# Targets loaded ahead of constants, tile 0's first subtraction ahead of the bases, and products moved by a visit in a graph network kernel

**Trace summary.** The page is one execution under the profiler, slowest core; times in us unless marked ns, Lnnn a source line. Parts: engine busy times, 40 slices in busy tenths (PEclk is TensorE's granted clock), DMA queues, the critical chain, the costliest instruction groups (busy, mean ns, idle before and its releaser), DMA issues.

```text
span 2043.9 us, 30989 instructions
## 1 busy us (share of the span) xinstructions
PE 1947.7 (95%) x6507; PEld 1050.3 (51%) x6507; DVE 1408.6 (69%) x2956; ACT 1138.9 (56%) x2112; POOL 1516.5 (74%) x1616
## 2 busy tenths in 40 slices
PE   5999999999999999999999999999999999999998
PEld 3655555555555555555544444444444444444444
DVE  6677777777777777777666666666666666666665
ACT  2555555555555555555555555555555555555555
POOL 6777777777777777777677777777777777777774
PEclk9999999999999999999999999999999999999999
DMA  8888888888888888888777777777777777777784
GB/s 278 268 247 250 251 245 252 244 255 244 253 246 251 248 248 252 244 254 244 228 226 230 240 231 238 233 237 235 235 239 231 239 231 239 232 238 236 234 239 147
DMA packets 182210, 491.19 MB, mean 240 GB/s; under 512 B 47549, under 2 KB 54077, under 8 KB 181794
## 3 DMA queue, kind: packets, MB, share of 16 engines
q0 software_dynamic: 128080, 419.94, 68.8%
q1 hardware_dynamic: 54098, 70.91, 10.4%
HBM read 465.12 MB, written 25.60 MB: 240 GB/s over the span
## 4 chain that ended last, share of the span: by engine, by line
DVE 24%; DMA 23%; PE 15%; ACT 15%; issue 12%; POOL 9%; DVEq 0%; POOLq 0%; SPq 0%; ACTq 0%
DVE low L865 17%; ACT high L631 15%; DMA rows<-x,ends 13%; DMA rows<-z,ends 10%; POOL rows L393 9%; PE psH L540 5%; DVE hot L813 5%; PE psA L525 4%; PE psA L521 3%; PE psA L522 2%; DVE psH L918 2%; DVEq L864 0%; DMA drow<-dst,rowi 0%; PE psX L589 0%; PE psA L534 0%
## 5 line engine op out<-in xcount | busy, mean ns | idle before, releaser
L865 DVE TENSOR_TENSOR low<-rows,high 128x512 fp32r<-128x512 f32 x1200 | 829.3, 692 | 589.3 <-ACT high L631 589.1
L631 ACT ACTIVATE high<-rows 128x512 fp32r<-128x512 f32 x1200 | 754.9, 630 | 859.5 <-DMA rows<-x,ends 428.2
L393 POOL DMA_INDIRECT rows<-x,ends x800 | 757.6, 947 | 251.0 <-DVE low L865 131.9
L393 POOL DMA_INDIRECT rows<-z,ends x784 | 741.7, 946 | 240.6 <-DVE low L865 120.9
L521 PE MATMUL psA<-high,hot 128*125 128x512 f32 x1200 | 620.0, 517 | 37.1 <-DVE low L865 24.7
L522 PE MATMUL psA<-low,hot 128*125 128x512 f32 x1200 | 474.3, 395 | 0.0
L525 PE MATMUL psA<-rows,hot 128*125 128x512 f32 x800 | 425.5, 613 | 0.0
L521 PEld LDWEIGHTS psA<-high,hot 128*125 128x125 f32 x1200 | 222.9, 186 | 386.9 <-DVE low L865 272.4
L540 PE MATMUL psH<-w,xT 128*125 128x512 f32 x800 | 407.8, 591 | 0.0
L540 PE MATMUL psH<-w,aT 128*125 128x512 f32 x800 | 407.5, 592 | 0.0
L518 PE MATMUL psC<-ones,hot 128*125 128x2 f32 x800 | 317.3, 397 | 5.7 <-DVE low L865 0.4
(11 more groups left out here) (109 smaller groups left out, 887.9 us busy)
## 6 DMA issues: line engine op xcount, KB each, us to landing
rows<-x,ends POOLq DMA_INDIRECT x800, 3.7
rows<-z,ends POOLq DMA_INDIRECT x784, 3.8
xT<-xcol SPq DMA_DIRECT2D x50, 250.0 KB, 4.0
xs<-x SPq DMA_DIRECT2D x50, 224.0 KB
z<-zo SPq DMA_DIRECT2D x50, 224.0 KB
xs<-z SPq DMA_DIRECT2D x50, 224.0 KB
out<-zo SPq DMA_DIRECT2D x50, 224.0 KB
w<-wT SPq DMA_DIRECT2D x2, 2048.0 KB, 10.4
```

The costliest lines, as they stand in the source:

```text
L393: pool.indirect_dma_start(rows[:, c, :], None, z1[0:LATE, :] if ahead else table[L], bass.IndirectOffsetOnAxis(ap=esrc[:, c:c + 1] if ahea ...
L631: act.activation(high[:, i % PARTS, :], rows[:, c, :], ACT.Copy).then_inc(s_high, 1)
L865: v.tensor_tensor(low[:, i % PARTS, :], rows[:, c, :], high[:, i % PARTS, :].bitcast(F32), ALU.subtract).then_inc(s_low, 1)
```

**Starting point.**

| what | value |
|---|---|
| median of 3 runs | 2049.97 us (2049.17 to 2050.86) |
| the profiled execution's own time | 2045.72 us |
| its span in the profile | 2043.9 us |
| TensorE matmuls busy | 1947.7 us (95%) |
| GpSimd busy | 1516.5 us (74%), 1616 instructions |
| VectorE busy | 1408.6 us (69%) |
| ScalarE busy | 1138.9 us (56%) |
| DMA moved | 491.19 MB, mean 240 GB/s |
| mean granted TensorE clock | 0.999 |

**Task.**

```python
# layer 0
agg = segment_sum(x[src], dst, n) / maximum(cnt, 1)[:, None]
h = x @ w_self.T + agg @ w_neigh.T + bias
x = layernorm(x + relu(norm(h) * gamma + beta))
# layer 1
h = norm(x) * gamma + beta
mean = segment_sum(h[src], dst, n) / maximum(cnt, 1)[:, None]
out = relu(mean @ W_l.T + b_l + h @ W_r.T) + x
x = layernorm(x + out)
```

**Modification.** The targets are loaded in two pieces ahead of all constants, and the constants are laid out anew, so that those needed first come in the first load. Both groups of source one-hots are made after the row count, and then tile 0's first subtraction. The gather of the target rows comes after 5 gathers rather than 7. The adjacency matmuls of tile 0's chunks 0 and 1 follow visit 1. The last tile's own products lie behind visits 13, 14 and 15 (before: two behind 14, one at the start of the next period), its transposes behind 10, and every tile's transposed copy and mean products come one visit earlier. The periods and SyncE's tiles, which were hardware loops over two tiles, are written out.

```diff
-EARLY = 7
+EARLY = 5
-C_IOTA, C_ID, C_THR, C_TRI, C_ONE = 0, 128, 256, 384, 512
-C_THRC, C_BASE, C_DUMP = 640, 641, 642 + NT
+C_IOTA, C_THR, C_THRC = 0, 128, 256
+C_BASE = C_THRC + 1
+C_DUMP = C_BASE + NT + 1
...
+C_ID = C_STEP + NT + 1
+C_TRI = C_ID + 128
+C_ONE = C_TRI + 128
-LAST_OWNT, LAST_OWNC, LAST_OWN = 11, 13, (14, 14)
+LAST_OWNT, LAST_OWNC, LAST_OWN = 10, 12, (13, 14, 15)
-C_CNT, C_RCP, C_AGG, C_AGGT, C_AGGC, C_MEAN = 3, 3, 5, 5, 8, (10, 11, 12, 13)
+C_CNT, C_RCP, C_AGG, C_AGGT, C_AGGC, C_MEAN = 3, 3, 5, 5, 7, (9, 10, 11, 12)
-def over_periods(eng, period):
-    period(0, 0, 0, -1, True, False, False)
-    period(1, 1, 0, 0, True, True, False)
-    with eng.Fori(1, NT // 2 - 1) as i:
-        period(2 * i, 0, i, i - 1, True, True, True)
-        period(2 * i + 1, 1, i, i, True, True, True)
...
+def over_periods(period):
+    for t in range(NT + 2):
+        period(t, t % 2, t // 2, (t - 1) // 2, t < NT, 1 <= t <= NT, t >= 2)
# SyncE
-            sp.dma_start(cst[:, 0:128], consts[:, 0:128]).then_inc(s_count, 16)
-            sp.dma_start(dall[:, 0:ER], dst.rearrange("(p e) -> p e", p=125)).then_inc(s_dall, 16)
-            sp.dma_start(cst[:, 128:], consts[:, 128:]).then_inc(s_const, 16)
+            for first, count in PIECES:
+                sp.dma_start(dall[first:first + count, 0:ER],
+                             dst.rearrange("(p e) -> p e", p=125)[first:first + count, :]).then_inc(s_dall, 16)
+            sp.dma_start(cst[:, 0:C_ID], consts[:, 0:C_ID]).then_inc(s_count, 16)
+            sp.dma_start(cst[:, C_ID:], consts[:, C_ID:]).then_inc(s_const, 16)
...
-                with sp.Fori(1, NT // 2) as i:
+                for i in range(1, NT // 2):
# TensorE
-            pe.wait_ge(s_const, 16)
             pe.wait_ge(s_before, 1)
-            pe.matmul(psX[:, 0, 0:1], before[:, :], ones[0:125, 0:1], start=True, stop=True).then_inc(s_pcount, 1)
+            pe.matmul(psX[:, 0, 0:1], before[:, :], unit[0:125, :], start=True, stop=True).then_inc(s_pcount, 1)
...
-                    if L == 0 and is_first(t):
-                        if c == 0:
-                            pe.wait_ge(s_shot, 2 * GROUPS)
-                        for b, block in enumerate((psX[0:PN, 0, :], psH[0:PN, 1, 0:128])):
-                            pe.matmul(block, shot[:, b, c, 0:PN], hot[:, c, :], start=(c == 0), stop=(c == MAIN - 1))
+                    if L == 0 and is_first(t) and c > 1:
+                        adjacency(c)
...
+                    if L == 0 and is_first(t) and c == 1:
+                        pe.wait_ge(s_shot, 2 * GROUPS)
+                        for q in range(2):
+                            adjacency(q)
...
                     if is_last(t):
-                        places = (0, C_AGGT + 1)
+                        places = (C_AGGT + 1,)
# VectorE
-            source_hots(0)
-            v.wait_ge(s_const, 16)
-            link(v.tensor_copy(ones2[:, :], ones[:, 0:2]))
-            v.wait_ge(s_dall, 32)
+            link(v.tensor_copy(ones2[:, :], unit[:, 0:1].to_broadcast([128, 2])))
+            v.wait_ge(s_dall, 48)
...
-            source_hots(1)
+            for b in range(2):
+                source_hots(b)
+            v.wait_ge(s_high, 1)
+            v.tensor_tensor(low[:, 0, :], rows[:, 0, :], high[:, 0, :].bitcast(F32), ALU.subtract).then_inc(s_low, 1)
```

More of the change, by code:

```diff
@@ L65 @@
 C_STEP = C_EPS2 + 1
-C_ALL = C_STEP + NT + 1
+C_ID = C_STEP + NT + 1
+C_TRI = C_ID + 128
+C_ONE = C_TRI + 128
+C_ALL = C_ONE + 128
 def constants(np):
@@ L320, in load_rows @@
                     if L == 0:
-                        hold(sp, s_u, t - 1, s_tick)
                         hold(sp, s_h, t - 1, s_tick)
                         sp.dma_start(xT[:, k, :, :], xcol[bass.ds(t, 1), :, :, :].rearrange("t p q m -> p (t q) m")).then_inc(s_xc[k], 16)
+                        hold(sp, s_u, t - 1, s_tick)
                     else:
@@ L453, in _ @@
             pe.matmul(psH[0:1, 0, 0:1], firstc[:, :], unit[:, :], start=True, stop=True).then_inc(s_pfirst, 1)
+            pe.wait_ge(s_before, 1)
+            pe.matmul(psX[:, 0, 0:1], before[:, :], unit[0:125, :], start=True, stop=True).then_inc(s_pcount, 1)
+            pe.wait_ge(s_falls, 1)
+            pe.matmul(psX[0:1, 0, 0:1], falls[:, :], unit[0:125, :], start=True, stop=True).then_inc(s_pfalls, 1)
             pe.wait_ge(s_const, 16)
-            pe.wait_ge(s_before, 1)
-            pe.matmul(psX[:, 0, 0:1], before[:, :], ones[0:125, 0:1], start=True, stop=True).then_inc(s_pcount, 1)
-            pe.wait_ge(s_falls, 1)
-            pe.matmul(psX[0:1, 0, 0:1], falls[:, :], ones[0:125, 0:1], start=True, stop=True).then_inc(s_pfalls, 1)
             pe.wait_ge(s_startc, 1)
@@ L478, in _, with adjacency @@
                         pe.matmul(psA[0:125, 0, :], same[:, :], grow[:, 0:D], start=True, stop=True).then_inc(s_gs, 1)
+                def adjacency(c):
+                    for b, block in enumerate((psX[0:PN, 0, :], psH[0:PN, 1, 0:128])):
+                        pe.matmul(block, shot[:, b, c, 0:PN], hot[:, c, :], start=(c == 0), stop=(c == MAIN - 1))
                 def visit(t, k, c):
@@ L614, in period @@
                             dense_step(t - 1, 1 - k, jp, c)
-                over_periods(pe, period)
+                over_periods(period)
         @block.scalar
         def _(act):
-            act.wait_ge(s_const, 16)
+            act.wait_ge(s_count, 16)
             eps = cst[0:PN, C_EPS:C_EPS + 1]
@@ L712, in period @@
                             dense_step(t - 1, 1 - k, jp, c)
-                over_periods(act, period)
+                over_periods(period)
         @block.vector
@@ L948, in period @@
                     for c in range(MAIN):
-                        if chunks:
-                            if c in SPLIT:
-                                split(t, k, c)
+                        if chunks and c in SPLIT and not (L == 0 and is_first(t) and c == 0):
+                            split(t, k, c)
                         if norms:
@@ L970, in period @@
                                 v.tensor_tensor(bconst[0:PN, 1, :], psC[0:PN, 1, :], vec[0:PN, 3, :], ALU.add).then_inc(s_bconst, 1)
-                over_periods(v, period)
+                over_periods(period)
 def kernel(x, src, dst, L0_gnn_w_self, L0_gnn_w_neigh, L0_gnn_bias, L0_gnn_gamma, L0_gnn_beta,
```

**Forecast.** The prediction took the order of gathers on GpSimd as the bound, with gains only from its pauses and the tail: 2050.0 - 2.0 (start) - 0.3 (layer boundary) - 0.7 (last period) = 2047.0 us, range 2043.5 to 2050.2.

**After the run.** New time over old: 0.9983, so close to no change.

| what | before | after |
|---|---|---|
| median of 15 runs each | 2049.85 us | 2046.15 us |
| lowest and highest | 2047.48, 2050.86 us | 2044.76, 2047.28 us |
| profiled execution's own time | 2045.72 us | 2046.42 us |
| its span | 2043.9 us | 2044.6 us |

The ratio of the two kernels is 0.9983, with a 95% interval from 0.9975 to 0.9991: the change makes the kernel 3.5 us faster, between 1.8 and 5.1 us. The predicted 2047.0 us lies 0.85 us above the measured median.

The account below looks back on a forecast made before the run.

Parts of the forecast that it names:

- within 0.2% of the kernel before: Whole kernel: time within 0.2% of before, chance 0.54, against 0.35 for faster and 0.11 for slower.
- GpSimd sets the pace: Middle of the kernel: gathers follow every 1.25 us without a pause, so loops written out and earlier products change nothing there.
- The strongest way to the other side: All 100 tiles: four engines fetching straight-line instructions, TensorE with 1.3% slack; 0.1 us lost per tile beyond it makes 2057 us.
- The pauses at the start: Tile 1's first two gathers come 2.80 and 2.77 us late; 2.0 us of the 5.0 at stake counted as won.
- the one-column load still comes last in the queue, so the count may hardly be earlier than 9.82 us: Setup loads: the row count would come hardly earlier than 9.82 us, a reason to count only part of the start's pauses.
- The four more one-hots on VectorE: Setup: eight source one-hots after the targets instead of four, against only 1.17 us idle before the gathered targets' copy.
- The layer boundary: Second tile's first gather waits 2.10 us on stores behind the last products; with TensorE backlogged, 0.3 us gained.
- The tail: Last period: one product of two matmuls (0.86 us) moves from behind the last gathers to where TensorE idles, gaining 0.7 us.

Follow-up runs that it names:

- order alone: Kernel before with only tile 0's first subtraction moved ahead of the bases and adjacency matmuls of chunks 0 and 1 behind visit 1: 2050.17 us, ratio 0.9984.
- loads alone: Kernel before with new loads, constants, one-hots and earlier target-row gather, but first subtraction and adjacency matmuls in their old places: 2049.18 us, ratio 0.9986.
- pieces alone: Kernel before with only the targets' load cut into 112 and 13 rows, at its old place between the constants' loads: 2046.5 us, ratio 0.9995.

**Why the prediction was right in sum, and which of its terms were off.**

The change made the kernel 3.5 us faster (ratio 0.9983, from 0.9975 to 0.9991; 2046.15 us against the 2047.0 us predicted), within 0.2% of the kernel before, as the prediction held most likely. That the sum came so near is partly luck: its term for the start rests on a step that was wrong, and its term for the tail came out at less than half. The main cause is the setup, that is the loads of targets and constants, tile 0's first subtraction and the adjacency matmuls: with the setup alone the kernel had a ratio of 0.9984 to the kernel before, with the loops written out alone 1.0005, with the products' places alone 1.0001, each within 0.0009.

- **GpSimd sets the pace: right.** The prediction read from the trace that gathers follow each other every 1.25 us without a pause, so that nothing but GpSimd's pauses can bring time. From 60 to 500 us there are 351 gathers after the change and 353 before, and from tile 5 to tile 25 both traces take 400 us for 320 gathers; writing out the loops of four engines moved nothing there.
- **The strongest way to the other side, instruction fetching beside a nearly full TensorE: did not happen.** The kernel with only the loops written out was within 0.14% of the kernel before, by its interval, and with the whole change TensorE is busy for 491.0 us of the stretch from 500 to 1000 us, instead of 492.8.
- **The pauses at the start, 2.0 us of 5.0: the right place, and at tile 1 more was won.** The prediction counted two pauses of GpSimd, ahead of tile 1's first and second gather. In the traces tile 1's second gather comes at 28.05 us instead of 31.59, 3.54 us earlier. The first pause is gone, because tile 0's first subtraction, which reads the buffer that this gather fills, no longer stands behind the bases (from which the chunks' one-hots are made) on VectorE; the second went from 2.77 to 1.25 us. With the two moves of order alone the first pause is gone too, with the new loads alone it is there (1.71 us). With the whole setup alone the kernel was 3.3 us faster, between 1.4 and 5.1 us, which does not refuse the 2.0. (The row of before puts the first pause down to a load of `ends`, but in all five traces with the old order the gather starts 1.5 us behind the start of that subtraction, at 27.88 us behind 26.37 before and at 26.41 us behind 24.92 with the new loads in the old order.)
- **How much of it lasts is less than the two traces first show.** At tile 5's first gather the lead of the trace after is down to 1.1 us, since single gathers in between took 1.1 to 1.4 us of GpSimd instead of 0.95. So that 3.54 us is close to the 3.5 us of the medians is in part chance. In the trace with the setup alone 2.6 us are left there, counted from each trace's first gather. From tile 1's second gather to tile 5's first one it took 82.1 and 82.2 us in the two traces with the new places of the products, the change and the change with its loops kept, and 79.6 to 80.7 us in the eight others; whether the places do this or the execution is not shown.
- **The step that failed is "the one-column load still comes last in the queue, so the count may hardly be earlier than 9.82 us".** The targets were converted at 7.09 us. What does it is the cut of their load into 112 and 13 rows, which the prediction passed over. In one load of 125 rows they were converted at 9.82, 10.88 and 12.91 us behind the first constants and at 10.68 us ahead of all of them; in two pieces they came at 8.21 and 8.15 us at the old place, and at 7.09 to 7.63 us ahead of the constants. With the new loads and the old order, but in one piece, the kernel lost the whole gain of these loads: a ratio of 1.0006 (0.9997 to 1.0015) instead of 0.9986 (0.9977 to 0.9995). The two ratios come from two chips, each against the kernel before on its own. The Trainium skill, page "DMA: Bandwidth & Descriptors", section "Why a DMA increments its semaphore by 16 and not by 1", says that a transfer is spread over the largest number of engines up to 16 that divides the slowest dimension on both of its sides. By that rule, as an estimate, 125 rows would go over 5 engines, 112 over 16 and 13 over 13. The landing times agree with it; no view of the traces shown here tells which engines carried a load.
- **The four more one-hots on VectorE: they cost less than the loads won, but not nothing.** The prediction set them against only 1.17 us of idle time ahead of the target rows' copy. They end at 15.7 us, and that copy still comes 1.2 us earlier (16.24 us instead of 17.43), since all that stands before them moved up with the targets. But the rows' gather starts 2.3 us earlier (10.04 us instead of 12.37), and VectorE no longer waits for the rows, so part of that lead went to what now stands ahead of the copy, the one-hots and the first subtraction.
- **The layer boundary, 0.3 us: the right wait, but its size is not settled.** In the two traces the second tile of layer 1 starts only 0.34 us earlier (1039.40 us instead of 1039.74), as forecast, but the wait there isn't a fixed one. It is a wait for stores, as the prediction has it, though the rows name VectorE's `low`: the subtraction that the gather needs ended at 1036.71 us before and 1035.68 us after. The last two stores ahead of it were issued at 1035.49 us before and at 1034.47 us after, and the gather started 4.25 and 4.93 us behind. From the last gather of layer 0 to the fifth of layer 1's second tile it took 35.0 to 35.1 us in five profiled kernels, the one before and the one with the setup alone among them, and 36.9 to 37.3 us in the other five, among them the change, the kernel with only the loops written out and the one with the new loads in the old order. In the first five that gather started 4.3 to 4.7 us behind the stores, in the others 4.9 to 5.1 us, and there one more gather took 2.2 us instead of 0.95. No part of the change goes with it, and no run here tells what makes the difference.
- **The tail, 0.7 us: less than half of it.** From the last gather's start to the end of the span it is 24.46 us in the trace after and 24.45 us in that of the change with its loops kept, against 24.78 to 24.81 us in the eight traces with the old places of the products: 0.3 us. The prediction put the moved product "where TensorE idles", but there was hardly any idle time there. The chain of waits near the end, before:

```profile
2020.68 0.86 PE psA L525 x2
2021.54 0.08 issue
2021.62 0.47 PE psA L521
2022.09 0.23 PE psA L522
2022.32 0.86 PE psH L540 x2
```

and after, where one more product stands between visit 9 and visit 10 (a visit is the matmuls of one chunk):

```profile
2021.75 0.86 PE psA L524 x2
2022.61 0.86 PE psH L543 x2
2023.47 0.23 PE psA L520
2023.70 0.23 PE psA L521
```

Before, 0.08 us lay idle between visit 9 and visit 10, and visit 10's first matmul took 0.47 us instead of 0.23. That is 0.32 us to fill; a product of 0.86 us doesn't fit there and pushes the end of visit 10 back by the rest, and 0.3 us are won.

The traces split the gain at the start in two. The row that makes `base`, without which no one-hot of a chunk is made, stands at

```profile
24.23 0.25 DVE L791 TENSOR_SCALAR base<-cst,far 128x51 f32<-128x51 f32 x1
```

before and at

```profile
23.18 0.25 DVE L795 TENSOR_SCALAR base<-cst,far 128x51 f32<-128x51 f32 x1
```

after. From its start to tile 1's second gather it is 7.36 to 7.39 us in the five traces with the old order (first subtraction behind the bases, adjacency matmuls ahead of visits 0 and 1), and 4.88 to 4.90 us in the five with the new one: the order wins 2.5 us, less the 0.7 us that the subtraction takes ahead of the bases. The loads set when `base` starts, and this varies: 19.6 to 20.4 us behind the first gather with the targets in two pieces ahead of the constants, 20.7 to 23.2 us with one load. Against the profile of before, which has the earliest of the four landings with one load, the time from the first gather to the second one of tile 1 was 1.7 us shorter with the order alone, 1.1 us with the loads alone and 2.8 us with both, so there the two nearly add up. The medians don't show it: the order alone had a ratio of 0.9984, the loads alone 0.9986, and both together 0.9984, on two chips, and intervals of about 1.9 us either way are too wide. How much of the 3.5 us each half brings stays open.

**What to carry to other kernels.**

Where one queue runs at a fixed pace from start to end, only its pauses, and what is left to do after its end, are worth anything: list them first, and ask of each what it waits for. Look at how a load is cut before looking at where it stands in the queue, and move what uses it along with it: the two pieces alone brought the targets 1.6 us earlier than in the profile before and won nothing that could be measured (ratio 0.9995, 0.9986 to 1.0004), since the gather that needs their count still stood behind seven others. Look for a lead again some tiles later, and not only where it is won: here 3.54 us were 1.1 us by tile 5. A product moved "into idle time" needs the gap read from the chain at that very place.

**What the runs showed of the hardware.**

- The 125 rows of 3.2 KB were converted at 9.8 to 12.9 us in four profiled kernels that load them at once, each time after a wait for them, and at 7.1 to 8.2 us in six that load 112 and 13 of them, three of these without a wait, beside the same gathers. The one load is not only later but also less even.
- The pace of the gathers is not the same in every execution: 320 gathers in layer 0 took 399.9 to 400.1 us in six profiled kernels, 400.7 us with the pieces alone, and 401.0 us in three (loops alone, order alone, loads alone). Over 1600 gathers those 1.1 us make 5.5 us, more than the change brings, so one profiled execution against another can't decide on 0.2%.
- Written out, the program fetched 1.66 MB of instructions in the profile instead of 0.33 MB, and the kernel with the loops alone written out had a ratio of 1.0005 (0.9996 to 1.0014) to the one before.
- Single gathers of 128 rows took up to 1.4 us of GpSimd instead of 0.95 in the first tiles and at the layer boundary, seldom 2.2 or 2.8 us. What they took beyond 0.95 us each, from tile 1's second gather to tile 5, was 0.9 to 3.4 us in sum, by trace.
